# Logits of the expert choice as extra columns of the V and output products, with the choice one iteration sooner

### What is the reference?

```python
x = layernorm(x + attention(x, q_w, k_w, v_w, q_b, k_b, v_b, out_w, out_b))   # 16 heads of 16, rotary positions
logits = x @ gate_w.T                                                          # 16 experts
p = sigmoid(logits); p = p / sum(p)
w, idx = top_k(p, 2); w = w / sum(w)
gate, up = split(einsum('th,ehf->etf', x, gate_up_proj), 2)
y = einsum('eti,eih->eth', silu(gate) * up, down_proj)
out = einsum('eth,te->th', y, combine(w, idx))
out = layernorm(x + out)
```

### What does the change do?

The layer norm's scale, its shift and the gate's product are linear in the row before the norm, so the logits are taken from two products that exist already. Sixteen columns are added to the V weights (minus the gate, plus its mean over the features) and to the output weights (the output weights times that), so that `vv` and `op` deliver, beside their 256 columns, the logits of the input rows and of the attention's output. VectorE adds the two parts, and ScalarE takes the exponential with the row's 1/deviation as scale. `xt`, `lg` and the copy of the transposed rows are gone. Since two halves of 272 columns do not fit one bank of 512, `vv` and `op` are split into two units each. The experts are chosen, counted and given their places one iteration sooner (`ps` at lag 5 instead of 6). The added columns are made in iteration 2 from weights that are loaded in two further forms, wo_rows (256 KB) and bo_rows (128 KB); a constant of 64 KB is added too.

```diff
 UNITS = [
-    (0, "pv3", 4), (0, "xt", 5), (0, "mt1", 3),
-    (1, "tr0", 4), (1, "tr1", 4), (1, "lg", 5), (1, "ps", 6),
-    (2, "at", 4), (2, "pv0", 3),
+    (0, "pv3", 4), (0, "mt1", 3),
+    (1, "tr0", 4), (1, "tr1", 4),
+    (2, "pv0", 3), (2, "at", 4),
     (3, "qk0", 0),
-    (4, "op", 4), (4, "pv1", 3),
+    (4, "op0", 4), (4, "pv1", 3), (4, "op1", 4),
     (5, "mt0", 2), (5, "qk1", 0),
-    (6, "vv", 2),
-    (7, "pv2", 3),
+    (6, "vv0", 2), (6, "vv1", 2),
+    (7, "pv2", 3), (7, "ps", 5),
 ]
 NAMES = [u[1] for u in UNITS]
 LAG = {u[1]: u[2] for u in UNITS}
 BANK = {name: n % 2 for n, name in enumerate(NAMES)}
+TAKEN_IN = {name: 2 if name[:2] in ("vv", "op") else 1 for name in NAMES}
...
-        wv = sb("wv", [P, KC, D])
-        wo = sb("wo", [P, KC, D])
+        wv = sb("wv", [P, KC, D + E])
+        wo = sb("wo", [P, KC, D + E])
         gw = sb("gw", [P, KC, E])
         bqk_sb = sb("bqk_sb", [P, 4])
         bo_sb = sb("bo_sb", [P, D])
+        bo_gate = sb("bo_gate", [P, E])
...
+        x_gate = sb("x_gate", [P, 3, ST, E])
+        xb_gate = sb("xb_gate", [P, ST, E])
+        y_gate = sb("y_gate", [P, ST, E])
...
-            for dst, src in ((wv[:], wvT.rearrange("(c p) n -> p c n", p=P)),
-                             (wo[:], woT.rearrange("(c p) n -> p c n", p=P)),
-                             (gw[:], gateT.rearrange("(c p) n -> p c n", p=P)), (bv_cols, bv.rearrange("(c p) n -> p c n", p=P)), (bo_sb[:], bo)):
+            for dst, src in ((wv[:, :, 0:D], wvT.rearrange("(c p) n -> p c n", p=P)),
+                             (gw[:], gateT.rearrange("(c p) n -> p c n", p=P)),
+                             (wo_turned, wo_rows.rearrange("(c p) n -> p c n", p=P)),
+                             (wo[:, :, 0:D], woT.rearrange("(c p) n -> p c n", p=P)),
+                             (bv_cols, bv.rearrange("(c p) n -> p c n", p=P)),
+                             (bo_cols, bo_rows.rearrange("(c p) n -> p c n", p=P)), (bo_sb[:], bo)):
                 sp.dma_start(dst, src).then_inc(s_w, 16)
...
             def residual(b):
                 pool.wait_ge(s_xn, 16 * b + 16)
                 if b >= 1:
-                    pool.wait_ge(emptied["op"], b)
+                    was_emptied(pool, b - 1, "op0")
+                    was_emptied(pool, b - 1, "op1")
                 else:
                     pool.wait_ge(s_bo, 1)
+                    pool.wait_ge(s_gate, 4)
                 pool.tensor_tensor(xb[:], xn[:], bo_sb[:].unsqueeze(1).to_broadcast([P, ST, D]),
                                    ALU.add).then_inc(s_xb, 1)
+                was_emptied(pool, b, "vv0")
+                was_emptied(pool, b, "vv1")
+                pool.tensor_tensor(xb_gate[:], x_gate[:, b % 3], bo_gate[:].unsqueeze(1).to_broadcast([P, ST, E]),
+                                   ALU.add).then_inc(s_xgb, 1)
...
-                if runs(i, 6):
-                    running_sums(i - 6)
...
                     scale_and_shift(i - 4)
+                if runs(i, 5):
+                    running_sums(i - 5)
...
-            def v_out(b):
+            def v_out(b, t):
+                name = f"vv{t}"
                 if b >= 2:
                     act.wait_ge(filled["pv3"], b - 1)
                 elif b == 0:
                     act.wait_ge(s_setup_pool, 3)
-                empty(b, "vv", V[:, b % 2, :, :, 0:DH], unit("vv").rearrange("p (t h d) -> p t h d", t=ST, h=H))
+                empty(b, name, V[:, b % 2, t, :, 0:DH], unit(name)[:, 0:D].rearrange("p (h d) -> p h d", h=H))
+                if b >= 3:
+                    act.wait_ge(s_xgb, b - 2)
+                empty(b, name, x_gate[:, b % 3, t], unit(name)[:, D:D + E])
...
             def exp_of_logits(b):
-                is_filled(act, b, "lg")
+                was_emptied(act, b, "op0")
+                was_emptied(act, b, "op1")
+                act.wait_ge(s_shift, b + 1)
                 if b >= 1:
                     act.wait_ge(s_route, ROUTE_STEPS * (b - 1) + 1)
-                nc.scalar.activation(sig[:], unit("lg")[:, 0:ST * E].rearrange("p (t e) -> p t e", t=ST),
-                                     ACT.Exp, scale=-1.0).then_inc(emptied["lg"], 1)
+                for t in range(ST):
+                    nc.scalar.activation(sig[:, t], y_gate[:, t], ACT.Exp, scale=rstd[:, t:t + 1]).then_inc(s_sig, 1)
...
-            def add_residual(b):
-                is_filled(dve, b, "op")
+            def add_residual(b, t):
+                name = f"op{t}"
+                is_filled(dve, b, name)
                 dve.wait_ge(s_xb, b + 1)
+                dve.wait_ge(s_xgb, b + 1)
                 if b >= 1:
                     dve.wait_ge(s_x1, ST * b)
-                V_.tensor_tensor(y[:], unit("op").rearrange("p (t d) -> p t d", t=ST), xb[:],
-                                 ALU.add).then_inc(emptied["op"], 1)
+                    dve.wait_ge(s_sig, ST * b)
+                V_.tensor_tensor(y[:, t], unit(name)[:, 0:D], xb[:, t], ALU.add).then_inc(emptied[name], 1)
+                V_.tensor_tensor(y_gate[:, t], unit(name)[:, D:D + E], xb_gate[:, t], ALU.add).then_inc(emptied[name], 1)
...
+                    dve.wait_ge(s_mean, 1)
+                    for k in range(KC):
+                        V_.tensor_tensor(wv[:, k, D:D + E], ps_score[:, 0, 2, 0:E], gw[:, k, :],
+                                         ALU.subtract).then_inc(s_gate, 1)
...
                 for step in range(8):
                     if runs(i, 2):
                         reduce_head(i - 2, 2 * step)
-                    if step == 1 and runs(i, 4):
+                    if step == 0 and runs(i, 6):
+                        slots(i - 6)
+                    elif step == 1 and runs(i, 4):
                         weigh(i - 4, 0)
+                    elif step == 2 and runs(i, 5):
+                        order_of_chances(i - 5)
                     elif step == 3:
                         if runs(i, 5):
-                            best_chances(i - 5)
+                            best_experts(i - 5)
                         if runs(i, 0) and i not in BY_DVE:
                             turn_cos(i, 0)
                     elif step == 4 and runs(i, 4):
-                        add_residual(i - 4)
+                        add_residual(i - 4, 0)
+                    elif step == 5 and runs(i, 4):
+                        statistics(i - 4)
                     elif step == 6 and runs(i, 5):
-                        pick(i - 5)
-                    elif step == 7 and runs(i, 5):
                         choose(i - 5)
                     if runs(i, 2):
                         reduce_head(i - 2, 2 * step + 1)
                     if step == 0 and runs(i, 3):
                         maxima_split(i - 3, 1)
-                    elif step == 1:
-                        if runs(i, 4):
-                            weigh(i - 4, 1)
-                        if runs(i, 6):
-                            slots(i - 6)
-                    elif step == 2:
-                        if runs(i, 5):
-                            order_of_chances(i - 5)
+                    elif step == 1 and runs(i, 4):
+                        weigh(i - 4, 1)
+                    elif step == 2 and runs(i, 5):
+                        best_chances(i - 5)
+                    elif step == 3 and runs(i, 5):
+                        pick(i - 5)
+                    elif (i, step) == (2, 2):
+                        dve.wait_ge(s_wog, 1)
+                        V_.tensor_copy(wo[:, :, D:D + E], ps_score[:, 1, 2, 0:KC * E].rearrange("p (c e) -> p c e", c=KC)
+                                       ).then_inc(s_gate, 1)
+                        dve.wait_ge(s_bias, 1)
+                        V_.tensor_tensor(bo_sb[:], ps_score[:, 0, 2, :], bo_sb[:], ALU.add).then_inc(s_bo, 1)
+                    elif (i, step) == (2, 4):
+                        dve.wait_ge(s_bog, 1)
+                        V_.tensor_copy(bo_gate[:], ps_score[:, 1, 2, KC * E:KC * E + E]).then_inc(s_gate, 1)
                     elif step == 4 and runs(i, 4):
-                        statistics(i - 4)
+                        add_residual(i - 4, 1)
...
-                elif name == "vv":
-                    for t in range(ST):
-                        for k in range(KC):
-                            mm = T.matmul(unit(name)[:, t * D:(t + 1) * D], xT_b[:, b % 4, k, t * P:(t + 1) * P],
-                                          wv[:, k, :], start=(k == 0), stop=(k == KC - 1))
+                elif name[:2] == "vv":
+                    t = int(name[2])
+                    for k in range(KC):
+                        mm = T.matmul(unit(name)[:, 0:D + E], xT_b[:, b % 4, k, t * P:(t + 1) * P], wv[:, k, :],
+                                      start=(k == 0), stop=(k == KC - 1))
...
-                elif name in ("at", "xt"):
-                    if name == "at":
-                        was_emptied(pe, b, "tr1")
-                    else:
```

(82 more changed lines are left out.)

8 lines of the change are left out of this document (1 added, 7 removed).

### Where does the old version spend its time?

The page is one execution under the profiler, slowest core; times in us unless marked ns, Lnnn a source line. Parts: engine busy times, 40 slices in busy tenths (PEclk is TensorE's granted clock), DMA queues, the critical chain, the costliest instruction groups (busy, mean ns, idle before and its releaser), DMA issues.

```text
span 624.8 us, 13477 instructions
## 1 busy us (share of the span) xinstructions
PE 543.4 (87%) x3919; PEld 413.0 (66%) x3919; DVE 390.6 (63%) x1103; ACT 339.0 (54%) x721; POOL 377.5 (60%) x455
## 2 busy tenths in 40 slices
PE   5388999999999999999999899833699999999792
PEld 4255677677667667677667666522588888887582
DVE  2775667787787787787777766223256556565372
ACT  2225665775775766676676666520355555542053
POOL 6625655877877877877877732543156555666153
PEclk9777999999999999999999999957699999999797
DMA  9534344556435435434423550115355555553993
GB/s 292 158 93 113 85 131 113 147 158 167 135 112 144 135 104 148 133 101 129 129 74 111 145 184 27 43 44 183 96 160 165 163 162 168 160 166 103 321 360 134
DMA packets 97319, 88.96 MB, mean 142 GB/s; under 512 B 8576, under 2 KB 87680, under 8 KB 96864
## 3 DMA queue, kind: packets, MB, share of 16 engines
q1 hardware_dynamic: 87920, 67.17, 36.4%
q0 software_dynamic: 6864, 18.82, 9.7%
q10 hardware_dynamic: 2464, 2.11, 1.2%
HBM read 39.63 MB, written 27.10 MB: 107 GB/s over the span
## 4 chain that ended last, share of the span: by engine, by line
PE 66%; DVE 10%; ACT 10%; issue 6%; DMA 3%; POOL 2%; SPq 2%; ACTq 1%; POOLq 0%; DVEq 0%
PE ps_score L1101 11%; PE ps_unit L988 9%; PE ps_score L961 7%; PE ps_max L973 6%; PE ps_unit L1008 6%; PE ps_unit L1115 5%; PE ps_unit L1030 5%; PE ps_unit L993 5%; DVE negmax L702 4%; PE ps_score L1093 3%; ACT x L560 3%; DVE attn L729 2%; PE ps_score L1128 2%; ACT probs L510 2%; PE ps_unit L1023 1%
## 5 line engine op out<-in xcount | busy, mean ns | idle before, releaser
L702 DVE TENSOR_REDUCE negmax<-ps_max 128x2 f32<-128x512 f32 x256 | 169.8, 684 | 48.3 <-PE ps_max L973 48.0
L510 ACT ACTIVATE probs<-ps_score 128x1024 f32<-128x1024 f32 x128 | 130.6, 1024 | 56.5 <-PE ps_score L961 47.6
L484 POOL DMA_INDIRECT ys_dram<-planes,answer_i x79 | 76.0, 962 | 72.1 <-issue 44.7
L973 PE MATMUL ps_max<-stacks 96*128 96x256 bf16 x512 | 100.5, 280 | 12.8 <-DMA stacks<-planes 9.0
L408 POOL DMA_INDIRECT xs_dram<-x,slot_i x64 | 63.4, 991 | 38.9 <-DVE slot_i L753 22.4
L1101 PE MATMUL ps_score<-wgu,V 128*128 x316 | 83.1, 386 | 0.0
L416 POOL TENSOR_TENSOR rope_b<-rope_b,cst 128x512 f32<-128x512 f32 x30 | 38.2, 1273 | 69.0 <-ACT rope_b L519 69.0
L961 PE MATMUL ps_score<-stacks 98*128 98x256 bf16 x512 | 78.3, 276 | 0.7 <-ACT probs L510 0.7
L973 PEld LDWEIGHTS ps_max<-stacks 96*128 96x128 bf16 x512 | 47.3, 100 | 42.0 <-DVE negmax L702 16.1
L1008 PE MATMUL ps_unit<-probs,V 128*32 128x256 f32 x1024 | 69.1, 388 | 2.0 <-ACT rope_b L519 1.7
L988 PE MATMUL ps_unit<-xT_b,wqk 128*128 128x256 f32 x240 | 61.8, 404 | 7.5 <-DMA bqk_sb<-in_bqk 5.6
(11 more groups left out here) (156 smaller groups left out, 984.2 us busy)
## 6 DMA issues: line engine op xcount, KB each, us to landing
stacks<-planes SPq DMA_DIRECT2D x372, 64.0 KB
probs<-xs_dram SPq DMA_DIRECT2D x79, 129.0 KB, 2.2
xT_b<-in_xT SPq DMA_DIRECT2D x16, 256.0 KB, 2.7
wgu<-in_gup SPq DMA_DIRECT2D x8, 512.0 KB
xn<-in_x SPq DMA_DIRECT2D x16, 256.0 KB
stacks<-ys_dram SPq DMA_DIRECT2D x3, 1024.0 KB, 12.5
wgu<-ys_dram SPq DMA_DIRECT2D x3, 1024.0 KB, 14.5
out<-x SPq DMA_DIRECT2D x6, 512.0 KB, 3.7
```

What stands on the lines that cost most here:

```text
L484: pool.indirect_dma_start(out=ys_dram, out_offset=bass.IndirectOffsetOnAxis(ap=answer_i[:, u4:u4 + 1], axis=0), in_=yb[:, u4, :], in_offse ...
L510: nc.scalar.activation(probs[:, slot], ps_score[:, pair % 2], ACT.Exp, scale=SCALE).then_inc(s_exp, 1)
L702: V_.tensor_reduce(negmax[:, :, h // 8, h % 8], ps_max[:, h % 2], X, ALU.max, negate=True).then_inc(s_red, 1)
L973: mm = T.matmul(ps_max[:, head % 2, qt, :], stacks[0:QROWS, b % 3, 0, head, qt * P:(qt + 1) * P], stacks[0:QROWS, b % 3, 1, head, :], star ...
```

### What were the times without the change?

| | |
|---|---|
| median of three runs | 625.62 us (625.5 to 626.62) |
| the profiled execution's own time | 626.62 us |
| its span in the trace | 624.8 us |
| busy in the span: TensorE (PE) | 543.4 us (87%) |
| VectorE (DVE) / ScalarE (ACT) / GpSimd (POOL) | 390.6 / 339.0 / 377.5 us |
| first 25 us: DMA share, moved | 0.78, 245 GB/s |
| span from 400 to 430 us: PE busy, granted clock | 12.82 of 30 us, 0.56 |

### What was expected?

TensorE was taken to bound the kernel, busy 96.2 of 100 us. Gains of 19 us (11 full iterations), 4 us (emptying ones) and 4 us (end), less 3 us (start), take 24 us off 625.6: 601 us, between 592 and 613.

### What happened to the run time?

Run time went up by 0.98%.

The changed kernel takes 631.76 us (median of 10 runs, 628.57 to 636.13) against 625.75 us before (10 runs): a ratio of 1.0098, 95% interval 1.0069 to 1.0126. It is about 6 us slower, where 25 us less was forecast. The profiled execution is the slowest of the ten, 636.13 us with a span of 634.3 us, 9.5 us more than the span before.

| from ... to (us in the trace) | before | after | difference |
|---|---|---|---|
| begin to the second rotary product of iteration 4 | 83.97 | 89.83 | +5.9 |
| from there to the same product of iteration 15 | 251.40 | 256.52 | +5.1 |
| from there to the first pad row written | 90.1 | 88.4 | -1.7 |
| from there to the end | 199.3 | 199.5 | +0.2 |

A forecast was written before the change was run, and what follows sets the result against it.

The forecast's parts named there:

- The work removed: TensorE, each iteration: transposes 0.90 us, logits' products 1.07 us and 0.42 us of wait go, together 2.39 us; 2.15 us net.
- 0.4 us for new waits: Each iteration: second V unit waits for the second rotary product's bank, VectorE gets more small adds; 2.15 us becomes 1.75.
- The added columns: TensorE, each iteration: sixteen more columns on each of two products of 256, a sixteenth of 1.89 us twice, 0.24 us.
- The start: Start of the kernel: 0.45 MB more to load, 1.8 us, and small products waiting for VectorE, about 1 us; costs 3 us.
- The end: Last normalisation to next row writes: transposes, copy, products and choice leave the 4.6 us chain; row writes still queue; gains 4 us.
- The five emptying iterations: The five iterations after the 11 in which all stages run, partly bound elsewhere: half the gain, 4 us.
- The way to the other side: VectorE's queue and split units' bank waits stall TensorE 2.5 us per iteration, start costs 3 us: about 633 us; slower 0.08.
- VectorE's queue: Steady iterations: VectorE's in-order queue, with the split units' bank waits, stalls TensorE by 2.5 us in each iteration.

### Why was the prediction wrong?

The forecast was 601 us, 25 us faster; measured were 631.76 against 625.75 us, ratio 1.0098 (1.0069 to 1.0126). The main cause is the split of V's and the output's product into two units each, which the sixteen added columns forced. It costs 2 us in every iteration. That is shown from both sides: the split alone, put into the kernel before, took it from 625.19 to 652.05 us and an iteration from 22.89 to 24.90 us; V and the output's product left in one unit each, without the added columns, which cost 0.16 us of an iteration, brought the changed kernel to 603.17 us and its iteration from 23.32 to 21.30 us.

- **The work removed.** The forecast took 2.39 us of TensorE time out of each iteration (transposes 0.90 us and logits 1.49 us, their waits counted with them) and put 0.24 us in, 2.15 us net. The direction was right: TensorE's busy time fell by 5.8 us in 100, and with undivided units, without the added columns, an iteration was 1.59 us shorter than before. The 0.80 us missing there from 2.39 us are covered by one new wait that the split does not make: TensorE still stood idle for 1.01 us before the last product of the probabilities with V. In the new table of units only the short unit `ps` stands between this product and the one before it, so that the two share a bank and the second waits until ScalarE has copied the first out; before the change they followed each other on different banks. The forecast had no term for this, and no run put the old order of the banks back.
- **The step that failed: 0.4 us for new waits.** The forecast saw that the second V unit would wait for the bank of the second rotary product, but it priced all new waits at 0.4 us. By the trace three units of an iteration wait, two of the products of the probabilities with V (0.60 and 1.23 us) and the second V unit (0.43 us), 2.26 us together, the longest being the one just named. The 2.39 us removed, less these waits and 0.42 us for the longer products, make a loss of 0.29 us; measured was one of 0.43 us. The waits of 0.60 and 0.43 us come straight from the split, and with undivided units both are gone: of the two halves only one is left between a rotary product and the next unit on its bank, and one half (0.92 to 0.97 us) is shorter than what the readers need, two instructions of VectorE and then two of ScalarE behind an exponential of 1.02 us.
- **How long the third wait lasts is set by ScalarE's row of instructions.** Before the change V was read in one instruction ahead of an iteration's last exponential. Now its second half is read behind it, and the reading of the logits' columns and their two exponentials were added to the same stretch: twelve instructions without idle time, 4.63 us instead of 3.91. Moving the copy that the third unit waited for to the front of that stretch left the iteration at 23.35 us, since the wait went to the next unit that needs something from the same stretch. Moving the normalisation, 1.09 us, out of it took the iteration to 22.36 us and the kernel to 615.61 us, 9.6 us faster than before the change. The share of busy time of ScalarE, two thirds, had shown none of this.
- **The added columns.** Estimated at a sixteenth, 0.24 us. The four halves of 272 columns took 3.93 us from start to next start, 0.42 us more than the two undivided units (3.51 us). With the split alone the four halves, of 256 columns, took 3.77 us: so the columns cost 0.16 us, less than estimated, and the other 0.26 us come from the cutting, for which the forecast had no term. The Trainium skill, Perfetto Trace Analysis, section Matmuls, says that groups should rotate through banks so that reading one overlaps the next. The traces agree: with two banks in turn the product behind the output's unit did not wait when that unit was whole (1.73 us), and waited 0.60 us when only a half (0.92 us) covered the reading.
- **The start.** Estimated at 3 us. Leaving out the set-up of the gate's columns brought 629.04 us, by the ratios to the kernel before 3.7 us less: about right.
- **The end.** From the last normalisation to the first pad row it became 3.4 us shorter, near the estimated 4 us. The five emptying iterations, from which 4 us were expected, became 1.7 us longer. ScalarE's row took part in that: TensorE waited 4.3 us there for copies of the products with V, and the stretch from iteration 15 to the first pad row became 5.6 us shorter with the normalisation moved, 2.7 us with the one copy moved.
- **The way to the other side** was put at 633 us in the prediction, with 2.5 us of stalls in an iteration, 3 us of start and nothing won at the end. It named the split's bank waits, rightly, and VectorE's queue, wrongly: VectorE was less busy than before, and the waits ended with ScalarE. That its time came so near is in part luck, since the end did win 3.4 us.

What stays open: how much of the 28.6 us that the undivided units won belongs to the sixteen columns (by the traces 0.16 of 2.02 us in an iteration) and how much to the different choice of experts in that run, whose stretch from the first pad row to the end was 1.7 us shorter; and what the shared bank of the last two products with V costs by itself. Whether the clock at the start spreads the run times was not settled either.

### What carries over to other kernels?

When units take turns on two banks, a unit's length is also the cover for reading the bank before it: ask, for a split, whether what is left between a unit and the next on its bank still covers the readers, and price the difference in every place where it happens, and the cutting itself. Taking out or moving a unit changes the turn of the banks, so look which units come to share a bank with only a short one between. A wait that is taken away can be met again at the next unit: look for what ends it. An engine that is two thirds busy can pace a stretch by its order alone, so read its timeline through one iteration, and move what has slack, not just the one instruction that the wait names.

### What did the runs show of the hardware that was not expected?

In the changed kernel TensorE stood idle for 16.55 us in the start, the granted clock fell to 0.50 of full, the lower of its two levels (1.2 of 2.4 GHz), and stayed there in the profiled execution until about 51 us, while the first maxima, the gate's products and two rotary products ran. Over the ten runs of the changed kernel the time goes with the mean granted clock: 0.946 at 628.57 and 629.21 us, 0.941 at 630.13 to 630.56 us, 0.933 to 0.936 at 632.97 to 636.13 us. With 24 products in that idle time the granted clock stood at 1.00 until these ended, and after an idle time of 5.66 us the first maxima ran at 0.50. In the kernel before they ran at 0.50 too, after 8.99 us. The length of the idle time alone did not set the return: with the normalisation moved full clock was back at about 44 us after 17.03 us of idle time, with the copy put ahead at about 50 us after 15.25 us.
